# First attention of a decoder layer: rotation's sum and gating on VectorE, plain fp32 scores, mix inside the queries' chunk

**Profiler page.** One profiled execution on the slowest core, in us unless ns is written; L12 is line 12 of the kernel. 1 busy time (PEld: TensorE's weight loads), 2 busy tenths in 40 slices (PEclk: granted clock), 3 DMA queues, 4 the chain that ended last, 5 costly groups with the idle time before them and its releaser, 6 DMA issues.

```text
span 306.4 us, 4265 instructions; the slowest of 8 cores (303.4 to 306.7 us)
## 1 busy us (share of the span) xinstructions
PE 281.1 (92%) x1419; PEld 224.6 (73%) x1419; DVE 282.0 (92%) x386; ACT 237.7 (78%) x439; POOL 69.1 (23%) x59
## 2 busy tenths in 40 slices
PE   5498989899999999998998999999999999699996
PEld 2376678677787787886787788887887867488885
DVE  2499999999999999998997999999999989999993
ACT  2589887968879679995989889878878785777850
POOL 1121053623606416330012412412312000000000
PEclk9589999999999999999999999999999999799999
DMA  5999999899888988999799999998987963959900
GB/s 112 358 332 350 337 325 314 234 275 258 257 237 265 288 246 245 282 294 341 234 287 320 345 325 338 303 288 285 296 266 248 305 217 120 349 206 293 335 2 34
DMA packets 13414, 82.31 MB, mean 269 GB/s; under 512 B 1744, under 2 KB 2256, under 8 KB 3920
## 3 DMA queue, kind: packets, MB, share of 16 engines
q1 hardware_dynamic: 13392, 82.04, 84.2%
HBM read 81.77 MB, written 0.26 MB: 268 GB/s over the span
## 4 chain that ended last, share of the span: by engine, by line
DVE 28%; PE 27%; issue 18%; POOL 11%; DMA 7%; ACT 7%; SPq 0%; ACTq 0%; POOLq 0%; DVEq 0%
DVE w_low L587 17%; PE ps_proj L117 5%; PE ps_proj L118 5%; PE ps_proj L119 5%; POOL tok_q L966 3%; POOL z L981 3%; ACT w_high L312 3%; DMA raw<-in_k 3%; DMA raw<-in_xo 2%; POOL ssq L974 2%; DMA raw<-in_xq 2%; POOL ssq L978 2%; PE ps_out L117 2%; PE ps_out L119 2%; PE ps_out L118 2%
## 5 line engine op out<-in xcount | busy, mean ns | idle before, releaser
L587 DVE TENSOR_TENSOR w_low<-raw,w_high 128x1024 fp32r<-128x1024 f32 x150 | 191.0, 1310 | 5.6 <-ACT w_high L312 5.5
L312 ACT ACTIVATE w_high<-raw 128x1024 fp32r<-128x1024 f32 x150 | 150.2, 1069 | 9.8 <-DMA raw<-in_k 4.1
L117 PE MATMUL ps_proj<-w_high,xt_high 128*128 128x512 f32 x152 | 63.8, 420 | 6.5 <-DVE xt_low L640 5.2
L119 PE MATMUL ps_proj<-w_high,xt_low 128*128 128x512 f32 x152 | 61.0, 401 | 0.0
L118 PE MATMUL ps_proj<-w_low,xt_high 128*128 128x512 f32 x152 | 61.0, 401 | 0.0
L117 PEld LDWEIGHTS ps_proj<-w_high,xt_high 128*128 128x128 f32 x152 | 29.4, 194 | 14.2 <-DVE w_low L587 6.3
L119 PEld LDWEIGHTS ps_proj<-w_high,xt_low 128*128 128x128 f32 x152 | 29.5, 194 | 6.8
L118 PEld LDWEIGHTS ps_proj<-w_low,xt_high 128*128 128x128 f32 x152 | 29.7, 195 | 5.5
L117 PE MATMUL ps_out<-w_high,left_high 128*128 128x512 f32 x76 | 31.6, 416 | 0.0
L119 PE MATMUL ps_out<-w_high,left_low 128*128 128x512 f32 x76 | 30.1, 396 | 0.0
L118 PE MATMUL ps_out<-w_low,left_high 128*128 128x512 f32 x76 | 30.0, 395 | 0.0
(11 more groups left out here) (213 smaller groups left out, 446.5 us busy)
## 6 DMA issues: line engine op xcount, KB each, us to landing
raw<-in_gu SPq DMA_DIRECT2D x10, 1024.0 KB, 6.6
raw<-in_q SPq DMA_DIRECT2D x8, 1024.0 KB, 7.8
raw<-in_gate SPq DMA_DIRECT2D x8, 1024.0 KB, 8.0
raw<-in_o SPq DMA_DIRECT2D x8, 1024.0 KB, 6.2
raw<-in_xk SPq DMA_DIRECT2D x8, 1024.0 KB, 7.4
raw<-in_xv SPq DMA_DIRECT2D x8, 1024.0 KB, 6.7
raw<-in_xq SPq DMA_DIRECT2D x8, 1024.0 KB, 7.6
raw<-in_xo SPq DMA_DIRECT2D x8, 1024.0 KB, 7.3
```

The source lines that it names most:

```text
L117: pe.matmul(out, lh, rh, start=first, stop=False)
L119: return pe.matmul(out, ll, rh, start=False, stop=last)
L312: act.activation(w_high[:, c % SPLIT, half(h), :], raw[:, c % RAW, half(h), :], ACT.Copy).then_inc(act_high, 1)
L587: dve.tensor_tensor(w_low[:, c % SPLIT, half(h), :], raw[:, c % RAW, half(h), :], w_high[:, c % SPLIT, half(h), :].bitcast(F32), ALU.subtr ...
```

**Starting point.**

- time, median of 3: 310.25 us (310.22 to 311.26)
- the profiled execution: 309.38 us, its span 306.7 us on the slowest core
- busy share of the span: PE 92%, DVE 92%, ACT 78%, POOL 23%
- 80 to 110 us, busy: PE 28.23, DVE 30.00, ACT 24.50, POOL 13.92 us of 30
- 110 to 130 us, busy: PE 19.43, DVE 19.84, ACT 16.80, POOL 6.99 us of 20
- DVE w_low (L587), 49 from 20 to 118 us: mean 1334 ns
- DVE q_low (L667): 677 ns
- DVE z (L687), gate (L679), 128x512: 678, 675 ns
- DVE tok_k (L655), 128x256: 409 ns
- POOL tok_q (L966), z (L981): 1285, 1398 ns
- POOL ssq (L974), ssq (L978), 128x4: 1169, 1020 ns
- ACT squares (L386), their four readings: 284 ns, 218 ns each

**Reference program.**

```python
q = (h @ Wq.T).reshape(B, L, 32, 128)        # L = 128: one chunk
k = (h @ Wk.T).reshape(B, L, 8, 128)         # each k, v serves four heads
v = (h @ Wv.T).reshape(B, L, 8, 128)
q, k = rope(q), rope(k)                      # x * cos + rot(x) * sin
dt = softplus(h @ Win.T + dt_bias)
G = cumsum(dt * -exp(A_log_bias))            # per head, along the tokens
decay = where(causal, exp(G_i - G_j), 0)
y = (q @ k.T * decay) @ (v * dt)
y = y / sqrt(mean(y ** 2, -1) + 1e-5) * gnorm_w
gate = (h @ Wg.T).reshape(B, L, 32, 128)
out = (y * silu(gate)).reshape(B, L, 4096) @ Wo.T
```

**Change tried.** VectorE now adds the two halves of the rotation (after its own two products), for keys and queries. The turned queries and keys stay plain fp32, so their remainders are not made, and the scores are one plain fp32 matmul of 512 columns instead of three in fp32r. ScalarE makes the mean of the squares plus epsilon; GpSimd only raises it to the power of minus a half; VectorE gates y with the inverse root and the gate in one instruction per head. The gating stands ahead of both halves of a split instead of between them. TensorE's mix stands between the two halves of the queries' chunk (for the last group of `xk` 0).

```diff
         def rope(kind, g):
...
             turned.then_inc(dve_rope, 1)
+            dve.wait_ge(dve_rope, rotated(kind, g))
+            dve.tensor_tensor(straight, straight, crossed, ALU.add).then_inc(dve_turned, 1)
-        def low_k_turned(t): ...
-        def low_q_turned(g): ...

         def square_y(g):      # ScalarE
...
-                act.wait_ge(pool_mean, g)
+                act.wait_ge(pool_rms, g)
...
             squared.then_inc(act_square, 1)
+            act.wait_ge(act_square, g + 1)
+            act.activation(mean_square[:, :], ssq[:, :], ACT.Identity, bias=eps[:, :], scale=1.0 / P).then_inc(act_mean, 1)

         def apply_gate(g):    # VectorE
-            dve.wait_ge(act_square, g + 1)
+            dve.wait_ge(pool_rms, g + 1)
             dve.wait_ge(dve_gate, g + 1)
             if g >= 1:
                 dve.wait_ge(pe_tz, g)
-            dve.tensor_tensor(z[:, :], ps_y[:, :], gate[:, :], ALU.mult).then_inc(dve_z, 1)
+            for h in range(HPG):
+                cols = slice(h * P, (h + 1) * P)
+                gated = dve.scalar_tensor_tensor(out=z[:, cols], in0=ps_y[:, cols], scalar=inverse_rms[:, h:h + 1],
+                                                 in1=gate[:, cols], op0=ALU.mult, op1=ALU.mult)
+            gated.then_inc(dve_z, 1)

         for g in range(NG):   # VectorE
             if g >= 1:
                 apply_decay(g - 1)
-            if g == 2:
-                low_k_turned(1)
             low_due(position)
             rope("q", g)
             if g == 0:
-                low_k_turned(0)
                 cumulate()
             if g == 1:
                 rope("k", 1)
             if g >= 2:
                 low_z(g - 2)
-            low_due(position + 1, 0)
             if g >= 1:
                 apply_gate(g - 1)
-            low_due(position + 1, 1)
+            low_due(position + 1)
...
-            low_q_turned(g)
             low_due(position + 2, 0)
             make_gate(g)
             low_due(position + 2, 1)
...
         apply_decay(NG - 1)
         low_due(position)
         low_z(NG - 2)
-        low_due(position + 1, 0)
         apply_gate(NG - 1)
-        low_due(position + 1, 1)
+        low_due(position + 1)

-        def add_rope(kind, g): ...      # GpSimd
-        def normalise_z(g): ...
+        def invert_rms(g):
+            pool.wait_ge(act_mean, g + 1)
+            if g == 0:
+                pool.wait_ge(pool_const, 3)
+            else:
+                pool.wait_ge(dve_z, g)
+            pool.tensor_tensor(inverse_rms[:, :], mean_square[:, :], minus_half[:, :], ALU.pow).then_inc(pool_rms, 1)

         def scores(g):        # TensorE
-            keys, queries = (k_high[:, g, :], k_low[:, g, :]), (q_high[:, :], q_low[:, :])
-            product3(pe, ps_score[:, :], keys, queries, True, True).then_inc(pe_score, 1)
+            pe.matmul(ps_score[:, :], k_t[:, g, :], q_t[:, :], start=True, stop=True).then_inc(pe_score, 1)

         for g in range(NG):   # TensorE
-            project("q", g)
+            project("q", g, amid={KH: lambda: mix_values(g - 1)} if g >= 1 else {})
...
-            if g >= 1:
-                mix_values(g - 1)
             if g >= 2:
                 turn_z(g - 2)
             project("gate", g)
...
-        project("xk", 0)
-        mix_values(NG - 1)
+        project("xk", 0, amid={KH: lambda: mix_values(NG - 1)})
```

More of the change, by code:

```diff
@@ L162, in build @@
     zeros = sb("zeros", [P, WIDE], BF16)
-    k_high, k_low = sb("k_high", [P, NG, P], F32R), sb("k_low", [P, NG, P], F32R)
-    q_high, q_low = sb("q_high", [P, WIDE], F32R), sb("q_low", [P, WIDE], F32R)
+    k_t = sb("k_t", [P, NG, P])
     v_tok = sb("v_tok", [P, NG, P])
@@ L168, in build @@
     q_t, gate, decay, prob, square, z = (sb(s, [P, WIDE]) for s in ("q_t", "gate", "decay", "prob", "square", "z"))
-    ssq, minus_half = sb("ssq", [P, 3, HPG]), sb("minus_half", [P, HPG])
+    ssq, mean_square, inverse_rms, minus_half = (sb(s, [P, HPG]) for s in ("ssq", "mean_square", "inverse_rms", "minus_half"))
     xk_t, xv_tok = sb("xk_t", [P, KV_RING, WIDE]), sb("xv_tok", [P, KV_RING, WIDE])
@@ L204, in build @@
     pool_const, dve_softplus = sem("pool_const"), sem("dve_softplus")
-    dve_rope, pool_rope, pe_tk, act_tk, dve_tk, pe_tq, act_tq, dve_tq, act_v = (
-        sem(s) for s in ("dve_rope", "pool_rope", "pe_tk", "act_tk", "dve_tk", "pe_tq", "act_tq", "dve_tq", "act_v"))
+    dve_rope, dve_turned, pe_tk, act_tk, pe_tq, act_tq, act_v = (
+        sem(s) for s in ("dve_rope", "dve_turned", "pe_tk", "act_tk", "pe_tq", "act_tq", "act_v"))
     act_tanh, dve_gate, pe_decay, act_decay, pe_score, dve_prob, pe_y = (
         sem(s) for s in ("act_tanh", "dve_gate", "pe_decay", "act_decay", "pe_score", "dve_prob", "pe_y"))
-    act_square, pool_mean, pool_rstd, dve_z, pool_z, pe_tz, act_zt, dve_zt = (
-        sem(s) for s in ("act_square", "pool_mean", "pool_rstd", "dve_z", "pool_z", "pe_tz", "act_zt", "dve_zt"))
+    act_square, act_mean, pool_rms, dve_z, pe_tz, act_zt, dve_zt = (
+        sem(s) for s in ("act_square", "act_mean", "pool_rms", "dve_z", "pe_tz", "act_zt", "dve_zt"))
     act_ctx, dve_ctx, bar_ready, h_added = sem("act_ctx"), sem("dve_ctx"), sem("bar_ready"), sem("h_added")
@@ L348, in store_v, with store_k_turned, store_q_turned @@
             act.activation(v_tok[:, HPG * t:HPG * (t + 1), :], heads(bank("v", t)), ACT.Copy).then_inc(act_v, 1)
-        def high_k_turned(t):
+        def store_k_turned(t):
             act.wait_ge(pe_tk, t + 1)
-            act.activation(k_high[:, HPG * t:HPG * (t + 1), :], heads(ps_turn[:, :]), ACT.Copy).then_inc(act_tk, 1)
-        def high_q_turned(g):
+            act.activation(k_t[:, HPG * t:HPG * (t + 1), :], heads(ps_turn[:, :]), ACT.Copy).then_inc(act_tk, 1)
+        def store_q_turned(g):
             act.wait_ge(pe_tq, g + 1)
@@ L357, in high_q_turned @@
                 act.wait_ge(pe_score, g)
-            act.activation(q_high[:, :], ps_turn[:, :], ACT.Copy).then_inc(act_tq, 1)
+            act.activation(q_t[:, :], ps_turn[:, :], ACT.Copy).then_inc(act_tq, 1)
         def gate_tanh(g):
@@ L382, in square_y @@
             if g >= 1:
-                act.wait_ge(pool_mean, g)
+                act.wait_ge(pool_rms, g)
             for h in range(HPG):
                 cols = slice(h * P, (h + 1) * P)
-                squared = act.activation(square[:, cols], ps_y[:, cols], ACT.Square, accum_out=ssq[:, 0, h:h + 1])
+                squared = act.activation(square[:, cols], ps_y[:, cols], ACT.Square, accum_out=ssq[:, h:h + 1])
             squared.then_inc(act_square, 1)
+            act.wait_ge(act_square, g + 1)
+            act.activation(mean_square[:, :], ssq[:, :], ACT.Identity, bias=eps[:, :], scale=1.0 / P).then_inc(act_mean, 1)
         def high_z(g):
@@ L399, in store @@
                 if g == 0:
-                    act.wait_ge(pool_rope, 2 + NG)
+                    act.wait_ge(dve_turned, 2 + NG)
                 else:
@@ L485, in _ @@
                 store_v(g // 2)
-                high_k_turned(g // 2)
+                store_k_turned(g // 2)
             if g >= 1:
@@ L493, in _ @@
             high_due(position + 1)
-            high_q_turned(g)
+            store_q_turned(g)
             if g >= 1:
@@ L962, in _ @@
     def _(pool):
[L963 to L971, removed]
+        def invert_rms(g):
+            pool.wait_ge(act_mean, g + 1)
             if g == 0:
                 pool.wait_ge(pool_const, 3)
-            pool.tensor_scalar(mean_square, sums, 1.0 / P, EPS, ALU.mult, ALU.add).then_inc(pool_mean, 1)
-            pool.wait_ge(pool_mean, g + 1)
-            if g >= 1:
[L977 to L981, removed]
+            else:
+                pool.wait_ge(dve_z, g)
+            pool.tensor_tensor(inverse_rms[:, :], mean_square[:, :], minus_half[:, :], ALU.pow).then_inc(pool_rms, 1)
         def add_bar(g):
@@ L1002, in _ @@
         pool.tensor_copy(pick[:, :], col("pick", 3 * NH)).then_inc(pool_const, 1)
-        add_rope("k", 0)
         for g in range(NG):
[L1005 to L1010, removed]
+            invert_rms(g)
         pool.wait_ge(bar_ready, 1)
@@ L1122, in turn_k @@
         def turn_k(t):
-            pe.wait_ge(pool_rope, rotated("k", t))
-            pe.wait_ge(*((dve_tq, 2) if t else (dve_xt, HALVES)))
+            pe.wait_ge(dve_turned, rotated("k", t))
+            pe.wait_ge(*((act_tq, 2) if t else (dve_xt, HALVES)))
             turn(ps_turn, summands["k"][0]).then_inc(pe_tk, 1)
         def turn_q(g):
-            pe.wait_ge(pool_rope, rotated("q", g))
-            pe.wait_ge(*{0: (dve_tk, 1), 1: (dve_tq, 1)}.get(g, (dve_zt, g - 1)))
+            pe.wait_ge(dve_turned, rotated("q", g))
+            pe.wait_ge(*{0: (act_tk, 1), 1: (act_tq, 1)}.get(g, (dve_zt, g - 1)))
             turn(ps_turn, tok_q).then_inc(pe_tq, 1)
@@ L1148, in scores @@
         def scores(g):
-            pe.wait_ge(dve_tq, g + 1)
-            pe.wait_ge(dve_tk, g // HPG + 1)
```

(6 more changed lines are left out.)

**After the run.** Change in run time: +2.6%.

The kernel after the change takes 318.64 us (median of 4, 317.97 to 319.25) against 310.75 us of the kernel before, measured beside it (median of 4, 310.22 to 316.60): a ratio of 1.026 (95% interval 1.022 to 1.030). One execution of the kernel before (316.6 us) and, further down, one of ten of the kernel with the mix put back (330.1 us) fell in a slower state of the chip, and the ratios leave them out. The profiled execution took 317.97 us, its slowest core (core 4) spans 316.2 us.

What follows compares the result with a forecast made beforehand. From 50 us to the first attention's end, VectorE's program was taken as the bound. Groups 2 to 7 add 4.8 us, the gating behind the loop some 2, group 1 returns about 1.5: about +5, so 315 us, range 308.5 to 319.

Steps and rivals of the forecast that it cites:

- By work alone VectorE gains about 0.3 us per group: VectorE, each group of four heads: dropped q_low and unstretched splits outweigh the new sum and four-part gating by about 0.3 us.
- The inverse root comes at 6.8 us behind apply_decay, and VectorE stands for it: Gating in each group: VectorE arrives 5.4 us after apply_decay, the inverse root at about 6.8; VectorE waits about 1.3 us.
- The plain fp32 score hides in TensorE's idle time: Scores on TensorE: plain fp32 costs perhaps 0.3 us more, hidden in TensorE's idle time.
- A group takes 12.8 us, 0.8 more: Groups 2 to 7: the wait less the work saved makes a group about 12.8 us, +4.8 us in all.
- Group 1 gives about 1.5 us back: Group 1: no z to turn and much GpSimd work gone, so about 1.5 us is saved.
- The gating behind the loop, some 2 us: Gating after the loop: meets the same chain with no rotation ahead of it, some 2 us more.
- The strongest way to the other side: Whole attention: chain keeps up, VectorE never stands, eight groups save 0.3 us each, 307.5 us; chance of faster 0.22.

**Why the prediction was right on the way and on the mechanism, and too small in size.**

**Main cause.** The change cost 8 us (318.6 us against 310.7) because of two changes in order, not because of the work it moved. The times of a group below run from one start of apply_decay, the product of scores and decay that makes the probabilities, to the next. The mix now stands in the middle of the queries' chunk. It still can't start before the probabilities, so the second half of the chunk and the turn of z (of two groups before) end later; ScalarE's squares, the mean and GpSimd's power follow on them; and the gating, which now needs the inverse root and no longer has half a split (VectorE's remainder of half a weight chunk, 1.13 us) ahead of it, makes VectorE stand, the engine that bounds the stretch. Per group of four heads VectorE lost 0.47 us before the cosine product of the rotation, whose queries come later too, and 0.95 us before the gating (idle, with the hand-over), 1.42 us in all. With both orders as before and all the moved work kept, the kernel took 306.6 us and a group 11.69 us instead of 13.11. With the mix alone put back it took 309.4 us (12.02 us a group), with the gating alone put back 311.9 us (12.16 us). The moved work by itself is a gain of about 1% (0.990, interval 0.987 to 0.992).

| mix | gating | moved work | time, us | a group, us |
|---|---|---|---|---|
| behind the chunk | between the halves | no (the kernel before) | 310.0 | 12.03 |
| inside | between the halves | no | 313.8 | 12.50 |
| behind | between the halves | yes | 306.6 | 11.69 |
| behind | ahead | yes | 309.4 | 12.02 |
| inside | between the halves | yes | 311.9 | 12.16 |
| inside | ahead | yes (the change) | 318.6 | 13.11 |

A group is group 5 of the change and group 6 of the others; groups 5 to 7 of one kernel agree within 0.02 us. The 318.6 us were measured beside 310.7 us of the kernel before and the other times beside 310.0, so differences between them are good to about 0.7 us.

The two orders do not add up: counted from 306.6 us, the gating's place costs 2.8 us, the mix's place 5.2, both 12.0. The times of the two kernels with the mix inside and the moved work hold 1.6 to 1.8 us each on their slowest core from TensorE's clock (below). Without that it is the same: from the first apply_decay to the last, on cores whose clock stayed at full speed there, the four kernels with the moved work take 84.0 us (both orders as before), 86.0 (gating ahead), 87.3 (mix inside) and 93.0 (both), so the orders cost 2.0, 3.2 and 9.0 us. The mix inside the chunk lets the gating start 6.93 us behind apply_decay at the earliest instead of 5.84, 1.09 later, and the gating ahead of the split brings VectorE there half a split, 1.13 us, sooner. The slack between the two hides either shift for the most part, and not their sum.

**"By work alone VectorE gains about 0.3 us per group": right.** 12.03 us fell to 11.69 with the orders as before, 0.34 us. The splits are no longer stretched by GpSimd (1.87 and 1.46 us became 1.21 each), and that pays for the sum (0.69 us) and for the four-fold gating (1.13 instead of 0.68 us) in place of q_low (0.68 us), the remainder of the queries that is no longer made.

**"The inverse root comes at 6.8 us behind apply_decay, and VectorE stands for it": right.** The gating began 6.93 us behind it in the change, 5.84 with the mix behind the chunk. The squares ended at 5.49 us (5.25 forecast). VectorE reached the gating at 6.0 us, not 5.4, since it had already stood 0.47 us before the cosine product.

**"The plain fp32 score hides in TensorE's idle time": right in the change**, where TensorE waited 1.4 to 2.0 us in each of groups 2 to 7 for the probabilities. By the starts on TensorE the score took 0.86 us instead of 0.70 for the three fp32r matmuls, less than the 0.3 us more that was forecast. With both orders as before TensorE was busy for 11.60 of 11.69 us, so there the score is close to counting. The score alone was not put back.

**"A group takes 12.8 us, 0.8 more": too small.** It was 13.11 us, 1.09 more. Two terms were mis-sized. VectorE stood 1.42 us instead of 1.3, and the moved work saved 0.34 us, where the sum took off 0.5 although the prediction itself had put the saving at about 0.3. The forecast also put the whole delay before the gating, and 0.47 us of it lies before the cosine product. In the change this second place does not lengthen the group. The chain through the turn of z, the squares and the power does not pass through the cosine product, and behind the start of the gating the rest of the group takes the same 6.18 us with the mix inside (13.11 - 6.93) as with the mix behind the chunk (12.02 - 5.84). The place counts only where the gating is covered, as in the 12.16 us with the gating alone put back. Over groups 2 to 7 the change cost 5.9 us on a core with an undisturbed clock, not 4.8.

**"Group 1 gives about 1.5 us back": wrong in sign.** It took 13.58 us instead of 12.53. In this group VectorE has two sums to make, for queries and keys (0.69 us each), and the gating in four (0.45 us more), against q_low (0.68 us) and a relief of three splits that had taken 1.26, 1.71 and 1.46 us instead of 1.21 (0.80 us together). Even with both orders as before the group took 13.02 us. The rest came with the mix inside: with it alone, in the kernel before, the group took 13.00 us instead of 12.53.

**"The gating behind the loop, some 2 us": right.** From the last apply_decay to the residual's sum it was 18.16 us instead of 16.28, with VectorE standing 1.54 us before `left_low` and 1.70 before `z`.

**What was not in the prediction: the clock.** In group 4 TensorE stood 2.0 us at the mix, and on three of the eight cores (1, 2 and 4) a stretch at 1.2 GHz followed in the same place; the group then took 14.97 us on core 4 against 13.39 on core 0. That is 1.6 us of the slowest core's time. On core 3 the same happened in group 2 (14.71 us against 13.11), and with the gating alone put back on four cores in group 2 (13.92 us on the slowest, against 12.15). In the kernel before, and in those with the mix behind the chunk, the granted clock was 1.00 on all cores from 50 to 140 us.

The terms of the forecast add to +5.3 us, and the two slowest cores differ by 9.5: group 1 makes 2.5 of the gap, groups 2 to 7 make 1.1, the clock 1.6, and an earlier start takes 0.7 back. The measured 318.6 us lies close under the upper end of the stated range, 319.

The strongest way to the other side, 307.5 us with the chain keeping up, is what the kernel does once both orders are put back (306.6 us): the condition was the right one, and the change did not meet it.

**What to carry to other kernels.**

When a small reduction's result becomes the operand of an instruction on the busiest engine, count the chain that makes it, instruction by instruction from its latest input, and leave other work ahead of its consumer: here half a split of 1.13 us ahead of the gating was worth 6.8 us over the seven groups and the end of the attention (318.6 against 311.9). Moving a matmul earlier in TensorE's program does not start it earlier when its input sets the time; it only pushes back what stood ahead of it (here the second half of the queries' chunk). Two delays that the slack hides one by one can cost far more than their sum, so try the parts of a change alone before judging the whole: here two of them spoiled a third that was worth 1%.

**What the runs showed of the hardware.**

- GpSimd's wide instructions hold up VectorE's where VectorE reads two tiles from SBUF. In the kernel before, a split that ran beside GpSimd's 128x512 sum (1.29 us) took 1.87 us instead of 1.21, and an instruction of 128x32 that takes 0.19 us in the kernel after took 1.07 us beside it, while q_low, with one operand in PSUM, took 0.68 us also beside GpSimd's product. The timeline of the kernel before, VectorE and GpSimd (group 6):

```profile
103.72 1.29 POOL L966 TENSOR_TENSOR tok_q<-tok_q,tok_k 128x512 f32<-128x512 f32 x1 [7.03 <-DVE tok_k L655]
104.23 1.87 DVE L587 TENSOR_TENSOR w_low<-raw,w_high 128x1024 fp32r<-128x1024 f32 x1
...
106.62 1.21 DVE L587 TENSOR_TENSOR w_low<-raw,w_high 128x1024 fp32r<-128x1024 f32 x1
107.33 1.40 POOL L981 TENSOR_TENSOR z<-z,ssq 128x512 f32<-128x512 f32 x1
107.75 0.68 DVE L667 TENSOR_TENSOR q_low<-ps_turn,q_high 128x512 fp32r<-128x512 f32 x1
```

  The Trainium skill's page "SBUF — State Buffer", section "Who interferes with whom", says that a VectorE instruction with two inputs in SBUF contends with a GpSimd instruction that reads SBUF, and that one with at most one input there, outside the modes that use two ports, does not. These rows agree in direction: the split lost 0.66 us, near the 0.78 us for which it lay beside the sum (104.23 to 105.01), and q_low lost nothing. GpSimd's mean of 128x4 lay beside that split too (104.97 to 106.15), but such a mean beside a later split (127.68 to 128.53) left it at 1.22 us. But GpSimd's time under way is not the time for which it holds VectorE up. The second split lay 0.50 us beside the product (107.33 to 107.83) and still took 1.21 us, and GpSimd's power of 128x4 (1.02 us, from 106.23) beside the same split cost it nothing that shows.
- The clock's fall in group 4 struck some cores and not others at the same idle time: core 4 had stood 2.00 us at the mix and went to a granted clock of 0.54, core 0 had stood 1.98 us and kept 1.00. In group 2 it fell on core 3 alone after 1.78 us, while the other seven had stood 1.77 to 1.81 us and kept it.
